# Moving an attention's output product by one tile, and three unread products ahead of two expert layers

**Trace summary.** The page is one execution under the profiler, slowest core; times in us unless marked ns, Lnnn a source line. Parts: engine busy times, 40 slices in busy tenths (PEclk is TensorE's granted clock), DMA queues, the critical chain, the costliest instruction groups (busy, mean ns, idle before and its releaser), DMA issues.

```text
span 1007.3 us, 20104 instructions
## 1 busy us (share of the span) xinstructions
PE 711.4 (71%) x7939; PEld 508.9 (51%) x7939; DVE 545.9 (54%) x1224; ACT 326.2 (32%) x618; POOL 288.2 (29%) x358
## 2 busy tenths in 40 slices
PE   2777399979958999867797685665385479984060
PEld 2655044446637787645564464454284267763040
DVE  6674866754446666478446575586301424455421
ACT  1111356623210233455332553454031136551010
POOL 2222011112445655201145355001302102230605
PEclk9885599988979999978798667588578679996575
DMA  9200000000100000000031000000142500005162
GB/s 340 106 1 1 8 7 7 3 1 23 34 24 1 2 2 2 3 1 1 9 133 67 1 1 1 1 2 1 28 146 80 216 1 2 2 3 208 40 171 59
DMA packets 30636, 43.69 MB, mean 43 GB/s; under 512 B 8816, under 2 KB 22256, under 8 KB 30048
## 3 DMA queue, kind: packets, MB, share of 16 engines
q1 hardware_dynamic: 23872, 36.13, 10.5%
q0 software_dynamic: 1808, 4.07, 1.4%
q10 hardware_dynamic: 4880, 2.43, 0.9%
HBM read 34.58 MB, written 7.60 MB: 42 GB/s over the span
## 4 chain that ended last, share of the span: by engine, by line
issue 44%; PE 26%; POOL 12%; DVE 7%; POOLq 6%; DMA 2%; ACT 2%; DVEq 1%; ACTq 0%
PE PS L781 9%; POOL ln_rstd L1416 3%; POOLq L1540 3%; POOL X L1539 3%; PE PS L789 2%; POOLq L1415 2%; PE PS L842 2%; PE PS L808 2%; PE PS L939 2%; POOL hatm L1549 2%; PE PS L947 1%; PE PS L834 1%; POOL slots L1544 1%; POOL mx L1457 1%; PE PS L821 1%
## 5 line engine op out<-in xcount | busy, mean ns | idle before, releaser
L1414 POOL TENSOR_TENSOR ln_var<-ln_mv,eps_col 128x1 f32<-128x1 f32 (+1 forms) x66 | 16.6, 251 | 243.1 <-DVE ln_mv L1619 220.1
L888 PE MATMUL PS<-HT,wx 128*128 128x512 f32 x160 | 81.8, 639 | 1.5 <-ACT HT L1077 1.5
L781 PE MATMUL PS<-HT,arena 128*128 128x256 f32 x320 | 80.2, 401 | 1.9 <-ACT HT L1079 1.0
L1539 POOL TENSOR_TENSOR X<-X,arena 128x512 f32<-128x512 f32 x40 | 50.6, 1268 | 82.5 <-DVE arena L1612 82.4
L781 PEld LDWEIGHTS PS<-HT,arena 128*128 128x128 f32 x320 | 62.2, 200 | 15.3 <-issue 2.9
L379 PE MATMUL PS<-pack_const,H 128*128 128x128 f32 x96 | 21.9, 384 | 64.1 <-DVE H L1624 50.9
L1612 DVE TENSOR_TENSOR arena<-arena,PS 128x512 f32<-128x512 f32 x40 | 27.4, 686 | 62.0 <-ACT arena L1309 62.0
L1612 DVE TENSOR_TENSOR hatm<-PS,pack_const 128x512 f32<-128x512 f32 x64 | 41.1, 685 | 29.1 <-PE PS L781 29.1
L896 PEld LDWEIGHTS PS<-wx,arena 128*128 128x128 f32 x320 | 43.0, 198 | 25.0 <-issue 16.4
L1518 POOL TENSOR_TENSOR probs<-probs,rden 128x512 f32<-128x512 f32 x32 | 32.7, 1042 | 76.6 <-DVE rden L2027 76.2
L379 PEld LDWEIGHTS PS<-pack_const,H 128*128 128x128 f32 x96 | 17.0, 200 | 68.1 <-DVE H L1624 54.9
(11 more groups left out here) (401 smaller groups left out, 1718.3 us busy)
## 6 DMA issues: line engine op xcount, KB each, us to landing
arena<-in_w SPq DMA_DIRECT2D x16, 512.0 KB, 5.3
arena<-in_w SPq DMA_DIRECT2D x8, 1024.0 KB, 11.2
wx<-in_moe SPq DMA_DIRECT2D x20, 192.0 KB, 2.4
arena<-in_attn SPq DMA_DIRECT2D x1, 3072.0 KB, 16.3
slots<-hat SPq DMA_DIRECT2D x1, 2048.0 KB, 8.7
arena<-in_attn SPq DMA_DIRECT2D x1, 2048.0 KB, 7.7
probs<-slots SPq DMA_DIRECT2D x8, 256.0 KB, 3.6
outs<-hatm ACTq DMA_DIRECT2D x8, 256.0 KB, 2.8
```

Source lines behind the costliest of these rows:

```text
L781: mm = pe.matmul(PS[:, (2 * (n % 2) + i) if rope else n % 4, 256 * c:256 * c + 256], weight[:, f * P:(f + 1) * P], tokens, start=True, sto ...
L888: mm = pe.matmul(bank(2 * h + i), wx[:, p, i], HT[:, 512 * h:512 * h + 512], start=True, stop=True)
L1539: pool.tensor_tensor(x, x, moe_t[:, h], ALU.add).then_inc(s["m_added"], 1)
```

**Starting point.**

| | before |
|---|---|
| median time | 1002.7 us (1001.89 to 1003.52) |
| profiled execution: its own time, span | 1009.32 us, 1007.3 us |
| TensorE matmul busy | 711.4 us (71%) |
| VectorE busy | 545.9 us (54%) |
| ScalarE busy | 326.2 us (32%) |
| GpSimd busy | 288.2 us (29%) |
| mean granted TensorE clock | 0.818 |

**Task.**

```
# a1 (x3 is alike: no rotary positions, keys and values from the context, its own mask)
q, k, v = xn @ Wq, *split(xn @ Wkv)          # 128 -> 16 heads x 64
q, k = apply_rope(pos, q) * SCALE, apply_rope(pos, k)
attn = softmax(where(causal_mask, neg, einsum('bhid,bhjd->bhij', q, k)))
out = einsum('bhij,bhjd->bhid', attn, v)
x = x + out.reshape(b, n, 1024) @ Wo

# f0 (f1 is alike): 8 routed experts and 2 shared ones, all computed for all tokens
scores = softmax(xf @ router_w)              # top 2 of 8 weigh the experts
g, u = einsum('nh,ehf->enf', xf, gate_w), einsum('nh,ehf->enf', xf, up_w)
y = einsum('enf,efh->enh', silu(g) * u, down_w)
x = x + shared + einsum('enh,ne->nh', y, combine)
```

**Modification.** In `x3` for all tiles and in `a1` for tiles 4 to 7 the output product of tile t-1 is issued between `turn(t)` and `context(t)` instead of after `values(t)`; it writes bank 3 instead of bank 6, and the units of `x3` use three banks instead of four. `x3` projects 12 units ahead of its first tile instead of 16, so its tiles 0 to 4 carry four units each (before: tiles 0 to 3). In tiles without units ScalarE copies the values ahead of the context. The following norm's root and normalisation move one tile later as well. Ahead of the turns of `f0` and `f1`, TensorE computes three products of 512 columns that nothing reads.

```diff
+        late64 = lambda name, t: name == "x3" or t >= 4
+        ahead64 = {"a1": 16, "x3": 12}
...
+            def unread_products(n):
+                for _ in range(n):
+                    pe.matmul(bank(3), ident, HT[:, 0:512], start=True, stop=True)
...
# TensorE, attention64
-                    elif not rope and n >= 4:
-                        pe.wait_ge(s["x3_staged"], n - 3)
+                    elif not rope and n >= 3:
+                        pe.wait_ge(s["x3_staged"], n - 2)
...
-                    if t:
+                    if t and late64(name, t - 1):
+                        pe.wait_ge(s["b_context_staged"], n)
+                    elif t:
                         pe.wait_ge(s["b_yadd"], n)
...
-                        mm = pe.matmul(PS[:, 6, 0:P], context64[:, c], ...
+                        mm = pe.matmul(PS[:, 3 if late64(name, t) else 6, 0:P], context64[:, c], ...
...
-                for n in range(8, 12):
+                for n in range(8, ahead - 2):
                     unit(n)
                 values(0)
-                for n in range(12, 16):
+                for n in range(ahead - 2, ahead):
                     unit(n)
                 for t in range(NT):
-                    more = range(16 + 4 * t, 20 + 4 * t) if t < 4 else ()
+                    more = range(32)[ahead + 4 * t:ahead + 4 * t + 4]
...
                     turn(t)
                     for n in more[1:2]:
                         unit(n)
+                    if t and late64(name, t - 1):
+                        output(t - 1)
                     context(t)
...
-                    output(t)
+                    if not late64(name, t):
+                        output(t)
+                output(NT - 1)
...
             deformable()
+            unread_products(3)
             layernorm_turn("f0")
             experts("f0")
...
             pe.wait_ge(s["rest_loaded"], 16)
+            unread_products(3)
             layernorm_turn("f1")
             experts("f1")
...
# ScalarE, attention64
-                    context(t)
+                    if projecting:
+                        context(t)
...
                     if t + 1 < NT:
                         values(t + 1)
+                    if not projecting:
+                        context(t)
...
# VectorE, attention64
-                    if t:
+                    if t and late64(name, t - 1):
+                        add(t - 1)
+                    elif t:
                         tile_norm(FOLLOWING[name], t - 1, (t - 1) % 2)
+                    if t >= 2 and late64(name, t - 2):
+                        tile_norm(FOLLOWING[name], t - 2, t % 2)
...
                     if t + 1 < NT:
                         denominators(t + 1)
-                    add(t)
+                    if not late64(name, t):
+                        add(t)
+                add(NT - 1)
+                tile_norm(FOLLOWING[name], NT - 2, 0)
                 tile_norm(FOLLOWING[name], NT - 1, 1)
```

More of the change, by code:

```diff
@@ L780, in unit @@
                             f = 2 * (u % 4) + c
-                            mm = pe.matmul(PS[:, (2 * (n % 2) + i) if rope else n % 4, 256 * c:256 * c + 256],
+                            mm = pe.matmul(PS[:, (2 * (n % 2) + i) if rope else n % 3, 256 * c:256 * c + 256],
                                            weight[:, f * P:(f + 1) * P], tokens, start=True, stop=True)
@@ L840, in output @@
                     pe.wait_ge(s["b_context_staged"], base + t + 1)
+                    if t:
+                        pe.wait_ge(s["b_yadd"], base + t)
                     for c in range(8):
-                        mm = pe.matmul(PS[:, 6, 0:P], context64[:, c], W[name + "_wo"][:, c * P:(c + 1) * P],
+                        mm = pe.matmul(PS[:, 3 if late64(name, t) else 6, 0:P], context64[:, c], W[name + "_wo"][:, c * P:(c + 1) * P],
                                        start=(c == 0), stop=(c == 7))
@@ L846, in attention64 @@
                 rest_of_ht(name)
+                ahead = ahead64[name]
                 for n in range(8):
@@ L1261, in unit @@
                     act.wait_ge(s["b_unit_ready"], 4 * base + n + 1)
-                    act.activation(pairs64[pair % 2][u // 4][:, 512 * (u % 4):512 * (u % 4) + 512], PS[:, n % 4], ACT.Copy,
+                    act.activation(pairs64[pair % 2][u // 4][:, 512 * (u % 4):512 * (u % 4) + 512], PS[:, n % 3], ACT.Copy,
                                    scale=0.125 if u < 4 else 1.0).then_inc(s["x3_staged"], 1)
@@ L1279, in context @@
                     last.then_inc(s["b_context_staged"], 1)
-                staged = name == "x3"
-                for n in range(12) if staged else ():
+                staged, ahead = name == "x3", ahead64[name]
+                for n in range(ahead - 2) if staged else ():
                     unit(n)
@@ L1285, in attention64 @@
                 values(0)
-                for n in range(12, 16) if staged else ():
+                for n in range(ahead - 2, ahead) if staged else ():
                     unit(n)
                 for t in range(NT):
-                    more = range(16 + 4 * t, 20 + 4 * t) if staged and t < 4 else ()
+                    projecting = ahead + 4 * t < 32
+                    more = range(ahead + 4 * t, ahead + 4 * t + 4) if staged and projecting else ()
                     for n in more[0:1]:
@@ L1530, in attention64 @@
                         normalise(t + 1)
-                    rstd(FOLLOWING[name], t, t % 2)
+                    if t and late64(name, t - 1):
+                        rstd(FOLLOWING[name], t - 1, (t - 1) % 2)
+                    if not late64(name, t):
+                        rstd(FOLLOWING[name], t, t % 2)
+                rstd(FOLLOWING[name], NT - 1, 1)
             def experts(name):
@@ L2030, in add @@
                     dve.wait_ge(s["b_y"], base + t + 1)
-                    tt(X[:, t], X[:, t], PS[:, 6, 0:P], ALU.add).then_inc(s["b_yadd"], 1)
+                    tt(X[:, t], X[:, t], PS[:, 3 if late64(name, t) else 6, 0:P], ALU.add).then_inc(s["b_yadd"], 1)
                     tile_statistics(FOLLOWING[name], t, t % 2)
```

**Outcome.** Slower: a run takes 0.72% more time than it did.

| | before | after |
|---|---|---|
| median time | 1003.12 us (999.3 to 1010.46) | 1012.52 us (1008.23 to 1016.2) |
| ratio | | 1.0072, 95% interval 1.0045 to 1.0099 |
| profiled execution: its own time, span | 1009.32 us, 1007.3 us | 1012.52 us, 1010.7 us |
| TensorE matmul busy | 711.4 us | 708.6 us |
| mean granted TensorE clock | 0.818 | 0.831 |

The kernel became 0.72% slower, about 7 us. (The two medians lie 9.4 us apart; what follows goes by the ratio and its interval.) The profiled execution of before was one of its long ones, so the spans, 3.4 us apart, understate this. Between these two executions TensorE works less and its mean clock is higher: what grew is waiting.

A forecast was written before the change was run, and what follows sets the result against it. TensorE was taken to set the pace where the change acts. 1002.7 us plus 2 lost in the attentions minus 7 gained at the expert layers gave about 998, set at 998.5 for doubt about the second layer; range 994.5 to 1003.5.

The forecast's parts named there:

- a gain of 7 us at the two expert layers: Both expert layers: net 3.5 us gained in each from the products that nothing reads, 7 us for both.
- 2 us lost in the attentions: Both attentions: 1 us lost in each, from tiles without projections and the moved output 6 at the end.
- The attentions lose 1 us each: Rotary and fourth-block attentions: no work is lost, but worse waits and the end cost an estimated 1 us each.
- 2.05 us in a hole of 0.74: End of each attention: output 6, 2.05 us, lies between last turn and last context, where the wait was 0.74 us.
- half a microsecond for the addition ahead of the last denominators: End of each attention: the addition put ahead of the last denominators costs about half a microsecond.
- Each tile without projections is 0.2 us worse: Such tiles: output fills the 0.74 us context wait but uncovers the 1.02 us values copy; about 0.2 us worse.
- Projecting fewer units ahead only moves work: Fourth block's attention: fewer projections ahead of the first tile only move work to tiles with holes; no separate loss given.
- The unread products win 3.5 us at each expert layer: Expert layer starts: clock gain capped at about 4.5 us, turns delayed about 1 us; net 3.5 us per layer.
- 10.4 us at the low clock: First expert layer's start: gate and up, router and second pair take some 10.4 us, 5.2 at 2.4 GHz.
- its strongest way to a slower kernel: Expert layers: clock falls anyway, products partly at 1.2 GHz delay both starts 1 to 2 us; about 1006 us.

**Why the prediction was wrong.**

The forecast was 998.5 us, a gain of 7 us at the two expert layers less 2 us lost in the attentions. The kernel took 1012.5 us against 1003.1, a ratio of 1.0072 (1.0045 to 1.0099). Two steps failed: the gain did not come, and the attentions lost more than forecast.

**Main cause.** The attentions lost the time. With the unread products taken out, the changed kernel still took 1.0037 of before (1.0006 to 1.0068); the products alone, in the kernel before, took 0.998 (0.9954 to 1.0006). Of the attentions' parts the changed end is the one whose removal undoes the loss. At the end, output 6, the output product of the last tile but one, now stands between the last turn and the last context. With only the end put back (output 6 between the last values and the last turn, ScalarE's copy of context 6 ahead of its copy of the values) and all else of the change kept, the kernel took 0.9997 of before (0.997 to 1.0024) instead of 1.0072. From the last scores to the last context each attention takes 13.6 us in the trace after the change and 10.2 before; in traces of three other kernels with the same end it is 11.9 us in the rotary attention and 11.9 to 13.6 in the fourth block's. The end does not do it alone: added by itself to the kernel before, it cost nothing that timing shows (0.9988, 0.9966 to 1.001). The second part lies in the fourth block: with its attention treated like the rotary one (16 units ahead, outputs late from tile 4 on only), and the rest of the change kept, the kernel took 1.002 (0.9988 to 1.0051).

**"The attentions lose 1 us each."** Right side, wrong size. The forecast did see that output 6 would stand between the last turn and the last context, and priced it at 2.05 us in a hole of 0.74, with half a microsecond for the addition ahead of the last denominators. These two terms alone add up to 1.8 us, so the 1 us does not follow from them. At 2.4 GHz the end does cost about that: 11.9 us instead of 10.2, in the rotary attention of the three other kernels. In the trace of the change it costs 3.4 us in each attention: 0.8 us for the later turn, and 2.6 us between turn and context (4.4 instead of 1.8). The later turn is hardly the addition's doing, as GpSimd begins to normalise the last probabilities 6.7 us behind the scores instead of 6.5; what the turn waits for is ScalarE's copy of context 6, put behind its copy of the values. And the product was priced at 2.4 GHz. But taking it out of its old place left TensorE idle for 2.18 us ahead of the last turn, the granted clock over the next stretch was 0.63, and output 6 took 3.44 us in the fourth block and 2.85 us in the rotary one, for 1.95 at 2.4 GHz. The old place had been a good one: there the product filled the very wait for the last probabilities. Part of this comes back just behind: up to the next layer's first product the end costs 3.4 us in the rotary attention, but 2.0 in the fourth block's, where before the last output product ran at the low clock (3.48 us, after the change 2.05).

**"Each tile without projections is 0.2 us worse."** The mechanism was right, the size half of what came: 8.7 us a tile instead of 8.3. The scores wait 1.21 us for ScalarE's copy of the values, which the output product used to cover.

**"Projecting fewer units ahead only moves work."** In the fourth block the opening, from the first unit to the second tile's scores, became 3.2 us shorter (18.6 instead of 21.8), 0.7 us of it because its first four units ran less at the low clock. The stretch from the second tile's scores to the last tile's became 4.7 us longer (64.89 instead of 60.15). That is 1.6 us lost, where the forecast had none. The tiles that project had no hole for more work: from the third tile's scores on, such a tile takes 11.3 to 11.8 us instead of 10.9, and TensorE idles 0.34 to 0.75 us ahead of its scores, where the output product used to stand.

**"The unread products win 3.5 us at each expert layer."** This is the step that took the gain away. The products did raise the clock at the start of the first layer: against the trace of before, gate, up and router took 3.8 us in place of 7.2, and the first addition came 3.75 us sooner, as forecast.

What failed is the term that they were to remove, 10.4 us at the low clock. It stood in the trace that the forecast was read from. In the traces of three kernels without the products, which up to this layer are the kernel before, only the first gate and up products were low (3.7 us); the router took 1.9 and the second pair 2.0, and the layer's last addition ended 66.6 us behind the last product ahead of the layer. With the products it ended at 67.2 us in three traces, and at 68.9 in three others, where the products themselves had run partly at the low clock (4.44 us instead of 2.74). In the second layer they did so in the trace of the change (4.14 us), as the forecast had feared for its strongest way to a slower kernel, and the last addition ended at 68.8 us, before at 68.7; over all traces it is 65.4 to 68.8 with the products and 66.3 to 68.7 without.

Nor did the gain last where it came: in all six traces with the products the clock fell behind the first layer's wait of 2.64 us for the routing (to 0.64 over the next 4 us in the changed kernel), and the following rotary attention's opening took 38.9 us instead of 36.5 to 37.2. With the products alone the kernel took 0.998 (0.9954 to 1.0006): about 2 us, not 7, and not clear of nothing. The Trainium skill, "TensorE: Matmul & The Clock Gate", section "HAM oscillation — how this bites in real kernels", tells of a matmul kernel whose array is throttled anew at each wait for its next slice of data, so that the cost is paid with every such wait. The traces agree in part: with the products the clock fell behind that wait, but in the three without them it held at 1.00 behind the same 2.64 us.

**What stays open.** Why the changed end costs much in the changed kernel and nothing that timing shows in the kernel before, although its 11.9 and 13.6 us stand in that trace, too. From first unit to the next layer's first product, the end alone made the two attentions 3.2 us longer (234.4 against 231.2) in one profiled execution each, and the ratios' intervals reach about 0.2 to 0.3% to either side. One trace is little for this: the rotary attention took 137.1 us in the changed kernel and 133.9 in the one in which only the fourth block's attention was treated otherwise. Nor is it settled whether the products cost something in the changed kernel: it took 1.0072 with them (1.0045 to 1.0099) and 1.0037 without (1.0006 to 1.0068), and the intervals overlap. So how the 7 us split between the end, the fourth block's earlier start and late outputs, and the products is argued from traces, not shown by times.

**What to carry to other kernels.**

Before a product is moved one tile later, look at what it covered in its old place, and go through the last tile by itself: there it stands on the critical path, behind an engine that has just idled. Price it at the lower clock if the wait ahead of it grows. A faster start is worth what is left of it at the end of its stage, so look for the next wait there. And a stretch at the low clock that is read from one execution may be shorter in the next: here 10.4 us in one trace were 3.7 in three others.

**What the runs showed of the hardware.**

A low stretch of TensorE's clock that is removed in one place can turn up in another. With the unread products the rotary attention's opening, some 80 us later, took 38.9 us in each of six traces, and 36.5 to 37.2 us in the four without. Of the four kernels whose opening is coded as before, the one with the products took 38.9 us, the others 36.5, 37.2 and 37.2. In the changed kernel the granted clock was 0.83 at 312 to 316 us, where TensorE was busy 1.19 of 4 us, and 0.74 over the next 4 us. In the kernel before, which is some 4 us later here, a stretch with 1.41 of 4 us busy and the one behind it both had 1.00.

The same wait does not always end in a low clock. Behind 2.64 us of waiting for the routing the next gate and up products took 3.2 to 3.3 us in the six traces with the products and 1.88 us in three without. In the second expert layer, behind a wait of about 2.55 us, the clock fell in three of the six traces with the products and held in the other three. Why the clock falls in one place and holds in another, the runs don't tell.
